# The sum of the two parts of the LSTM state taken by GpSimd, ahead of the second layer norm

## The edit

A new tensor `hl_sum` takes GpSimd's sum of the two parts, tile by tile, once the group of the tile has its last step; the allocator gives it the address of `hl_hi`, so the sum is taken in place. VectorE's first operation of a tile in the second norm then reads `hl_sum` alone.

```diff
+        hl_sum, = stage(("hl_sum", [P, TOK], F32))
...
@@ GpSimd, between the LSTM weights and the attention
+            for c in range(T):
+                pool.wait_ge(s["h_done"], NTH[4, 3, c // 4, 0] + 1)
+                lo, hi = hl_lo[:, cols(c, W)].bitcast(F32), hl_hi[:, cols(c, W)].bitcast(F32)
+                pool.tensor_tensor(hl_sum[:, cols(c, W)], hi, lo, ALU.add).then_inc(s["hl_sum"], 1)
...
@@ VectorE
             def add2(t, u):
                 v = v_r(u).rearrange("f (b n) -> f b n", b=PAIR)
                 x = X[:, cols(t, W)].rearrange("f (b n) -> f b n", b=PAIR)
-                dve.tensor_tensor(v, x, pairs(hl_lo, t, u % (GRP // PAIR)).bitcast(F32), ALU.add).then_inc(s["tmp_ready"], 1)
-                dve.wait_ge(s["tmp_ready"], t + (T + 1))
-                return dve.tensor_tensor(v, v, pairs(hl_hi, t, u % (GRP // PAIR)).bitcast(F32), ALU.add)
+                r = u % (GRP // PAIR)
+                dve.wait_ge(s["hl_sum"], t + (2 - r))
+                return dve.tensor_tensor(v, x, pairs(hl_sum, t, r), ALU.add)
             norm("2", add2)
```

More of the change, by code:

```diff
@@ L189, in build_program @@
                   "z1_copied", "z1_low", "gates_ready", "gates_read", "prod", "c_done", "tc_ready", "h_new",
-                  "h_high", "h_done"]
+                  "h_high", "h_done", "hl_sum"]
         names += ["xs_a", "q_pe", "k_pe", "v_pe", "q_hi", "k_hi", "q_lo", "k_lo", "v_c", "stk00", "stk01", "stk10", "stk11", "s_done",
```

## What the kernel has to compute

```python
# x: (32, 256, 128) float32: batches, tokens, features
x = _layernorm(x + _L0_gnn_ref(x, adj, ...))
x = _layernorm(x + _L1_gnn_ref(x, adj, ...))   # graph convolution, then LSTMs over windows of tokens
x = _layernorm(x + _L2_gnn_ref(x, W, adj))     # attention
x = _layernorm(x + _L3_gnn_ref(x, ...))        # edge attention

def _L1_gnn_ref(...):
    h = relu(adj @ (relu(adj @ (x @ Wg0 + bg0)) @ Wg1 + bg1))
    for p in range(1, 5):                       # windows of p tokens
        last = _lstm_last(Wih[p-1], Whh[p-1], bih[p-1], bhh[p-1], windows of h)
        h[:, last token of each window] = last
    return h
```

## The kernel as it stood

| | us |
|---|---|
| median of 3 runs | 950.09 |
| lowest, highest | 949.85, 950.40 |
| the profiled execution: its own time, its span | 954.22, 952.4 |

### Its profile

One profiled execution on the slowest core, in us unless ns is written; L12 is line 12 of the kernel. 1 busy time (PEld: TensorE's weight loads), 2 busy tenths in 40 slices (PEclk: granted clock), 3 DMA queues, 4 the chain that ended last, 5 costly groups with the idle time before them and its releaser, 6 DMA issues. The chain is left out here.

```text
span 952.4 us, 16946 instructions
## 1 busy us (share of the span) xinstructions
PE 835.4 (88%) x4880; PEld 640.0 (67%) x4880; DVE 677.1 (71%) x1679; ACT 638.2 (67%) x1454; POOL 84.6 (9%) x162
## 2 busy tenths in 40 slices
PE   5998798988999899999967768898888879898996
PEld 4663337887778799987842246566666644898896
DVE  5347795766798887786579747788778866556674
ACT  2556495555988777775546658888888859543486
POOL 1000001110001010000001001111111100112111
PEclk9998999999999999999989969999999989998899
DMA  3260001000000000000000076676667610000022
GB/s 100 77 215 34 0 0 45 1 0 2 22 1 1 23 1 1 1 1 1 1 0 0 8 170 131 143 169 146 146 149 171 147 37 0 1 0 1 23 67 89
DMA packets 42912, 50.58 MB, mean 53 GB/s; under 512 B 6384, under 2 KB 24944, under 8 KB 42352
## 3 DMA queue, kind: packets, MB, share of 16 engines
q1 hardware_dynamic: 41440, 49.57, 21.3%
q10 hardware_dynamic: 1296, 0.42, 0.3%
q0 software_dynamic: 128, 0.00, 0.0%
HBM read 12.21 MB, written 4.19 MB: 17 GB/s over the span
## 5 line engine op out<-in xcount | busy, mean ns | idle before, releaser
L970 ACT ACTIVATE ring<-bank,bl 128x512 f32<-128x512 f32 (+1 forms) x252 | 154.3, 650 | 58.6 <-PE bank L1079 57.9
L990 ACT ACTIVATE ring<-ring,den 128x256 f32<-128x256 f32 x256 | 127.6, 503 | 31.5 <-DVE den L716 31.5
L716 DVE CUSTOM_DVE_ANT_0 ring<-bank,mbias 128x256 f32<-128x256 f32 x256 | 97.8, 419 | 48.9 <-PE bank L1079 48.9
L1079 PE MATMUL bank<-stk 128*128 128x256 f32 x256 | 74.3, 373 | 28.2 <-DMA stk<-spl 27.4
L1079 PE MATMUL bank<-hl_hi,w_hi 128*128 128x512 f32 (+1 forms) x252 | 93.7, 372 | 5.1 <-DVE hl_lo L686 2.8
L1079 PE MATMUL bank<-hl_lo,w_hi 128*128 128x512 f32 (+1 forms) x252 | 93.4, 371 | 0.0
L1079 PE MATMUL bank<-hl_hi,w_lo 128*128 128x512 f32 (+1 forms) x252 | 93.2, 370 | 0.0
L1292 PE MATMUL bank<-ident,ring 128*128 128x128 f32 x512 | 79.4, 279 | 4.0 <-DVE pts L734 3.9
L1079 PEld LDWEIGHTS bank<-stk 128*128 128x128 f32 x256 | 42.2, 197 | 58.7 <-issue 25.4
L1079 PE MATMUL bank<-ring,cent 128*128 128x512 f32 x96 | 56.5, 677 | 19.7 <-DVE ring L702 10.1
L1292 PEld LDWEIGHTS bank<-ident,ring 128*128 128x128 f32 x512 | 59.1, 143 | 8.5 <-DVE pts L734 4.8
(11 more groups left out here) (212 smaller groups left out, 2099.9 us busy)
## 6 DMA issues: line engine op xcount, KB each, us to landing
stk<-spl SPq DMA_DIRECT2D x256, 128.0 KB, 2.4
ring<-in_x_tok SPq DMA_DIRECT2D x32, 128.0 KB, 2.1
X<-in_x_feat SPq DMA_DIRECT2D x4, 1024.0 KB, 9.7
out_x<-ring SPq DMA_DIRECT2D x32, 128.0 KB, 1.8
ring<-in_wih_t SPq DMA_DIRECT2D x4, 256.0 KB, 2.7
ring<-in_whh_t SPq DMA_DIRECT2D x4, 256.0 KB, 3.0
adjs<-in_adj SPq DMA_DIRECT2D x1, 256.0 KB, 3.0
adjt<-in_adj_t SPq DMA_DIRECT2D x1, 256.0 KB, 3.5
```

Source lines behind the costliest of these rows:

```text
L716: ins = dve.tensor_tensor_reduce(pr(j0)[:, h * N:(h + 1) * N], bank[3 + j0 % 2][:, h * N:(h + 1) * N], mbias[:, r, h, :], -1.0, -NEG, ALU. ...
L970: act.activation(ring[:, 2 * gate + u, 0:width], bank[2 * gate + u][:, 0:width], ACT.Tanh if gate == 2 else ACT.Sigmoid, bias=bl[:, p - 1, ...
L990: ins = act.activation(pr(j0)[:, h * N:(h + 1) * N], pr(j0)[:, h * N:(h + 1) * N], ACT.Exp, scale=-1.0, bias=den[:, j0, h:h + 1], accum_ou ...
L1079: return pe.matmul(o, l, r, start=first, stop=last)
```

## On the chip

Run time stayed within half a per cent, down by 0.46%.

| | us |
|---|---|
| predicted | 936.8 (934.0 to 940.5) |
| after, median of 20 runs | 947.50 (944.80 to 950.94) |
| before, median of 20 runs beside them | 951.39 (949.85 to 956.30) |
| ratio after to before | 0.9954, 95% interval 0.9941 to 0.9968 |
| the profiled execution after: its own time, its span | 949.62, 947.8 |

The kernel became 0.46% faster, about 4 us, where 14.5 less 1.2 had been forecast.

The account below looks back on a forecast made before the run. VectorE was taken to set the second norm's pace, with the other two engines the limit after the change; 950.1 - 14.5 (shorter norm) + 1.2 (VectorE slowed beside GpSimd) = 936.8 us, range 934.0 to 940.5.

Parts of the forecast that it names:

- 14.5 less 1.2: Second norm 14.5 us shorter, all on the path, less 1.2 us that VectorE loses beside GpSimd's sums.
- The gain of the norm: Second norm, between LSTM and attention: one strided add fewer per tile shortens it from 48.6 to 34 us, saving 14.5.
- The cost of GpSimd's work: LSTM's last state updates and the norm's first adds: VectorE loses 0.3 us in some four stretches, 1.2 us.
- The size of the step: The charge for VectorE running beside GpSimd: 0.3 us more per stretch, from a strided add of 1.37 us, 1.2 in all.
- three groups would be nearly summed by the LSTM's end: GpSimd before the LSTM's end: groups come free about every 5.7 us, need some 6 each; the last finishes near 505.
- The point behind it: Second norm: the last group's sums, finished near 505 us, are not read until about 517, so no tile waits.
- The way to no gain that was named: Sums stretch to 4 us each beside VectorE's strided reads, end near 544 us, later tiles wait; about 951 us.

## Review

### Why the prediction was wrong

**The gain of the norm was right.** The step took one strided add from each tile and used the third norm, which has a single add, as the model of what is left: 48.6 us to 34, all of it on the path. Measured: 34.57 us with the change, and 33.51 with GpSimd's sums left out, which brought the whole kernel to 935.5 us from 952.6. The other two engines did become the limit: TensorE is busy for 32.5 of the 34.57 us, and VectorE's products, which start 0.03 to 0.15 us after a ScalarE step ends, come every 1.76 us (514.09 to 535.22 us, 12 steps) instead of every 2.80.

**The cost of GpSimd's work was wrong, and it is the main cause of the outcome.** The prediction charged 0.3 us for each of four stretches beside GpSimd, 1.2 us in all. In fact the sums cost 9 to 10 us: 8.8 at the end of the LSTM, where the last state updates are on the path, and 0.4 to 1.1 at the head of the norm. With the sums left out the kernel took 935.5 us, about 11 us less than with them, and with the same additions made on unrelated data it took 946.8 us, and VectorE's timeline up to the norm is the same to 0.03 us. The cost is not in the data but in the two engines running such operations side by side. The balance comes near the outcome: the norm without sums is 15.1 us shorter than before, less 9 to 10 leaves 5 to 6, and 3.9 were measured between the medians (3.0 to 5.6 by the interval).

**The size of the step failed in two ways.** First, the unit: the price falls on each VectorE operation, not on each stretch of GpSimd work. An operation that meets a stream of sums took 0.95 to 1.06 us more, whether it took 0.69 or 0.42 alone, so the eight at the LSTM's end add up to 8.0 us. Second, the row: 0.3 us was read off a strided add that met only the last 0.44 us of one GpSimd copy (it ran from 508.49 to 509.91 us, the add started at 509.47). The trace of the kernel before held the right rows, in the middle of the LSTM, where GpSimd subtracts parts of the weights. VectorE's and GpSimd's timelines there, before:

```profile
304.98 0.68 DVE L664 TENSOR_TENSOR ring<-ring 128x512 f32<-128x512 f32 x1
...
306.30 0.43 DVE L684 CAST hl_hi<-ring 128x512 fp32r<-128x512 f32 x1
306.76 0.98 DVE L686 TENSOR_TENSOR hl_lo<-ring,hl_hi 128x512 fp32r<-128x512 f32 x1
307.67 1.77 DVE L664 TENSOR_TENSOR ring<-ring 128x512 f32<-128x512 f32 x1
...
310.48 1.39 DVE L684 CAST hl_hi<-ring 128x512 fp32r<-128x512 f32 x1
```

```profile
307.28 1.60 POOL L443 TENSOR_TENSOR w_lo<-ring,w_hi 128x512 fp32r<-128x512 f32 x1
...
309.99 1.61 POOL L443 TENSOR_TENSOR w_lo<-ring,w_hi 128x512 fp32r<-128x512 f32 x1
```

The same product takes 0.68 us alone and 1.77 beside a subtraction, the cast 1.39 instead of 0.43. The durations of GpSimd's four subtractions there, 1.3 to 1.6 us, were used for the sums and were themselves already durations beside VectorE's operations; VectorE's side of the same microseconds doesn't enter the prediction. With 0.96 and 1.09 us more in these two rows, say 1.0 for each of the eight operations, and up to 1.1 for the head of the norm, the sum would have read 950.1 - 14.5 + 8.0 + 1.1 = 944.7 us. This is hindsight in part: the rows give the price, but the eight and the 1.1 are counted in the profile after.

The Trainium skill, "SBUF — State Buffer", section "Who interferes with whom", states that VectorE and GpSimd share one pair of SBUF ports under an exclusive lock, and that VectorE enters this contest with two SBUF inputs against a GpSimd operation that reads SBUF, or with a copy or cast in its two-port mode against any. These runs agree: 0.69 to 1.75 us for two-input operations beside sums, 0.69 unchanged beside fills with zeros, 0.42 to 1.26 for the casts beside those fills, and 0.68 unchanged for products with one input in PSUM. That the casts were in the two-port mode is not shown, since the profile doesn't name it.

**That three groups would be nearly summed by the LSTM's end was too early.** They were forecast to come free every 5.7 us and to need 6 us each; in the kernel before, the state of the first three is written by 480.3, 485.7 and 491.2 us, every 5.5. But the LSTM's own delay pushed the later ones back, the sums took 6.0 to 6.7 us a group, and the last eight ran from 498.2 to 510.7 us instead of ending near 505. The point behind it held: no tile of the norm waited for its sum.

**The way to no gain that was named,** sums of 4 us each that hold up the last tiles, did not occur: the longest took 2.1 us. The kernel lost most of its gain the other way, through VectorE's own operations.

### What to carry to other kernels

Work handed to GpSimd isn't free for VectorE: before counting on it, look up VectorE's operations in the same microseconds as a like GpSimd operation in the trace, and charge the extra time to each VectorE operation on the path (here about 1 us for each). Where VectorE waits anyway, or has one input in PSUM, the price is small: three operations stretched by 2.8 us ahead of such a wait passed on only 0.8, and products from PSUM kept 0.68 us. No run placed all the sums there; with all of them moved behind the LSTM, where every second operation of VectorE reads PSUM, the kernel took 943.4 us (ratio to before 0.9899) instead of 947.5 (0.9954), although the sums were the same. And a stage that is like the one to be, here the third norm, forecast the new length within 0.6 us.

### What the runs showed of the hardware

- VectorE and GpSimd alternate operation by operation: beside a stream of sums VectorE starts an operation every 1.67 us (490.89, 492.57, 494.24, 495.90), and GpSimd starts its four sums in between (490.45, 492.06, 493.73, 495.39). Neither gets two turns in a row there, and both are slowed, GpSimd from 1.29 us, its first sum while VectorE was idle, to 1.67 (median).
- It depends on how an operation reads: VectorE's operations with one input in PSUM don't notice the sums; its two-input operations don't notice GpSimd filling SBUF with zeros, but its fp32 casts within SBUF do, by 0.45 to 0.85 us each.
